# Filling products in TensorE's waits, low parts ahead of late shifts, and attention rows scaled after the powers, in an eight-core graph and expert kernel

### What does this kernel compute?

```python
for l in range(3):                       # x is layernorm(x) at the start
    si = x @ attn_w[l, :d]
    sj = x @ attn_w[l, d:]
    scores = si[:, :, None] + sj[:, None, :] + attn_b[l]
    scores = where(scores >= 0, scores, 0.2 * scores)
    scores = where(mask, scores, -inf)
    agg = einsum('bij,bjd->bid', softmax(scores), x)
    h = layernorm(x + agg, g1[l], beta1[l])
    ff = gelu(h @ W1[l] + b1[l]) @ W2[l] + b2[l]
    x = layernorm(h + ff, g2[l], beta2[l])
# then, on x + residual: two layernorms, x_attn = n @ attn_w.T + attn_b + x,
# y = gelu(x_attn @ fc1.T + fc1_b) @ fc2.T + fc2_b of the half's own expert, gelu(y @ next_w.T + next_b), + residual
```

### What does the change do?

It has four parts. TensorE gets fills, products of 512 columns into a PSUM bank that is not in use then: four after each of the third and fourth blocks of neighbour transposes in the opening, and at both borders six ahead of the last score row and five after it. VectorE takes the low parts of hidden tiles 0 and 1 of half A ahead of the shifts of half B's last two tiles, and its other work between low parts moves one place later in the first layer. ScalarE takes the norms of those two tiles behind hidden tiles 2 and 4 in place of 1 and 3. On GpSimd the attention rows of later layers are scaled after all first powers of the first layer, ahead of the doubling of the betas.

```diff
@@ gpsimd @@
                 for i in range(L):
                     step(pool.tensor_tensor(row_s[:, i, 1], row_s[:, i, 1], b2_rows_in[:, i], ALU.add))
+
+            def scaled_rows():
+
                 pool.wait_ge(later_rows_in, 16)
                 pool.wait_ge(k_dots_done, 1)
                 for i in range(1, L):
@@
                 if l == 0:
+                    scaled_rows()
                     pool.tensor_tensor(row_s[:, 0:L - 1, 3], row_s[:, 0:L - 1, 3], row_s[:, 0:L - 1, 3], ALU.add)\
                         .then_inc(betas_doubled, 1)
@@ vector @@
-                first_shift(B, 2)
-                first_shift(B, 3)
                 for k in range(KH):
                     hidden_low(A, k)
+                    if k < 2:
+                        first_shift(B, 2 + k)
                     if l and 2 <= k < (5, 6)[l - 1]:
                         split_low(next(chunks))
-                    elif l == 0 and k == 1:
+                    elif l == 0 and k == 2:
                         split_low(next(chunks))
-                    elif l == 0 and k in (3, 5):
-                        score_rows((k + 1) // 2)
+                    elif l == 0 and k in (4, 6):
+                        score_rows(k // 2)
@@ scalar @@
                     hidden(A, k)
-                    if k in (1, 3):
-                        first_norm(B, 2 + k // 2)
+                    if k in (2, 4):
+                        first_norm(B, 1 + k // 2)
@@ tensor @@
+            def fill(count):
+
+                for i in range(count):
+                    pe.matmul(g_bank[0][:, 0:U], ident16[:], nbr[:, i % 2, 0:U], start=True, stop=True)
+
@@
             for it in range(UR):
                 turn_neighbours(it)
+                if it >= 2:
+                    fill(4)
@@
                     if l and t == 1:
-                        s_rows(l, 1, 2, UR)
+                        s_rows(l, 1, 2, 3)
+                        pe.wait_ge(ff_moved, (HALVES * l - 1) * UR + 3)
+                        fill(6)
+                        s_rows(l, 1, 3, UR)
+                        fill(5)
```

### What does the profiler show before the change?

One profiled execution on the slowest core, in us unless ns is written; L12 is line 12 of the kernel. 1 busy time (PEld: TensorE's weight loads), 2 busy tenths in 40 slices (PEclk: granted clock), 3 DMA queues, 4 the chain that ended last, 5 costly groups with the idle time before them and its releaser, 6 DMA issues.

```text
span 354.6 us, 5358 instructions; the slowest of 8 cores (350.7 to 354.6 us)
## 1 busy us (share of the span) xinstructions
PE 312.2 (88%) x1790; PEld 220.5 (62%) x1790; DVE 268.1 (76%) x724; ACT 218.9 (62%) x357; POOL 207.6 (59%) x325
## 2 busy tenths in 40 slices
PE   2358999799899699989989969998999799899996
PEld 0346888268378477737737757783774575354485
DVE  3999697868899789868989968966957646936521
ACT  2787597674572376789366337677829346835832
POOL 0417487946947559756793746979978764600000
PEclk9977999989999899999999969999999899999999
DMA  7999803210120000015110002100520000000101
GB/s 179 272 271 183 270 11 97 83 59 7 54 62 0 0 2 0 1 62 177 52 45 28 0 0 70 50 1 0 168 72 1 1 2 1 0 2 0 59 2 59
DMA packets 11437, 21.28 MB, mean 60 GB/s; under 512 B 1425, under 2 KB 8081, under 8 KB 11282
## 3 DMA queue, kind: packets, MB, share of 16 engines
q1 hardware_dynamic: 11120, 20.88, 20.4%
q10 hardware_dynamic: 290, 0.07, 0.1%
HBM read 19.89 MB, written 1.05 MB: 59 GB/s over the span
## 4 chain that ended last, share of the span: by engine, by line
PE 40%; DVE 23%; POOL 22%; issue 6%; ACT 6%; DMA 2%; DVEq 0%; POOLq 0%; ACTq 0%
PE ff L1333 8%; POOL rstd L325 7%; PE agg L1269 7%; PE agg L1309 6%; PE work L1309 6%; DVE prob L581 5%; PE ff L1379 4%; DVE junk L497 4%; POOL prob L352 4%; POOL var_e L324 3%; POOL h L361 2%; POOL h L362 2%; PE work L1359 2%; DVE h L613 2%; PE agg L1392 2%
## 5 line engine op out<-in xcount | busy, mean ns | idle before, releaser
L1269 PE MATMUL agg<-X,prob 128*128 128x257 f32 x288 | 71.7, 401 | 6.0 <-ACT prob L995 4.6
L1333 PE MATMUL ff<-w2s,prob 128*128 128x256 f16 x576 | 66.3, 276 | 3.0 <-DVE prob L636 3.0
L1269 PEld LDWEIGHTS agg<-X,prob 128*128 128x128 f32 x288 | 55.6, 199 | 15.9 <-ACT prob L995 8.2
L352 POOL TENSOR_TENSOR prob<-prob,nbr_t 128x512 f32<-128x512 f32 x43 | 51.1, 1208 | 22.8 <-DVE prob L581 22.8
L1333 PEld LDWEIGHTS ff<-w2s,prob 128*128 128x128 f16 x576 | 56.5, 99 | 11.5 <-DVE prob L636 3.8
L1309 PE MATMUL work<-inT,w1s 128*128 128x512 f16 x192 | 47.5, 390 | 8.3 <-DVE prob L636 7.7
L948 ACT ACTIVATE h<-h,shift,rstd 128x256 f32<-128x256 f32 x48 | 27.5, 596 | 34.3 <-POOL shift L333 27.2
L324 POOL TENSOR_TENSOR var_e<-mv,eps_row 128x1 f32<-128x1 f32 (+1 forms) x66 | 17.3, 263 | 48.7 <-DVE mv L667 23.3
L1309 PE MATMUL agg<-inT,w1s 128*128 128x512 f16 x192 | 44.1, 379 | 0.0
L325 POOL TENSOR_TENSOR rstd<-var_e,neg_half 128x1 f32<-128x1 f32 (+1 forms) x66 | 38.9, 589 | 5.2
L995 ACT ACTIVATE prob<-prob,s 128x512 f32<-128x512 f32 x48 | 33.5, 716 | 13.2 <-POOL prob L352 12.6
(11 more groups left out here) (149 smaller groups left out, 553.4 us busy)
## 6 DMA issues: line engine op xcount, KB each, us to landing
chunk<-in_w SPq DMA_DIRECT2D x20, 512.0 KB, 4.4
prob<-in_adj SPq DMA_DIRECT2D x8, 512.0 KB, 13.6
row_s<-in_rows SPq DMA_DIRECT2D x1, 1536.0 KB, 26.0
h<-in_x SPq DMA_DIRECT2D x2, 512.0 KB, 6.4
nbr<-in_x SPq DMA_DIRECT2D x2, 512.0 KB, 4.0
attn_row<-in_attn_rows SPq DMA_DIRECT2D x1, 512.0 KB, 26.6
out<-nbr_t SPq DMA_DIRECT2D x2, 256.0 KB, 2.1
out<-nbr_t SPq DMA_DIRECT2D x4, 128.0 KB, 1.9
```

What stands on the lines that cost most here:

```text
L352: pool.tensor_tensor(prob[:, 1 - half, t], prob[:, 1 - half, t], nbr_t[:, t, half * U:(half + 1) * U], ALU.subtract)\
L1269: ins = pe.matmul(sum_bank[half][r][:, 0:D + 1], prob[:, 1 - half, t, r * P:(r + 1) * P], X[:, t, :], start=(t == 0 or bool(near) and t == ...
L1333: ins = pe.matmul(ff[r % 2][:, 0:D], hid[:, k, i, r * P:(r + 1) * P], w2s[:, slot, j, k], start=(k == 0 and i + j == 0), stop=(k == KH - 1 ...
```

### How fast was the old version?

| | us |
|---|---|
| median of 3 runs | 355.77 |
| lowest, highest | 355.61, 355.98 |
| the profiled execution's own time | 356.39 |
| span of its slowest core (core 1) | 354.6 |
| spans of all cores | 350.7 to 354.6 |

### Faster or slower?

The kernel now needs 2.4% less time.

The changed kernel takes 347.11 us (median of 4 runs, 346.74 to 347.70) against 355.69 us for the kernel before in the same comparison (355.31 to 355.98). The ratio is 0.9761, 95% interval 0.9744 to 0.9778: 7.9 to 9.1 us less. Times and ratios here leave out executions in which the cores of one die showed a lower clock and ran some per cent longer. The profiled execution has spans of 342.4 to 345.0 us by core, where those of before were 350.7 to 354.6.

A forecast was written before the change was run, and what follows sets the result against it. One chain passing between engines bounds the kernel; TensorE, 88% busy, counts through its gaps and the clock after them. Gains 2.3 + 0.8 + 2.0 + 1.5 + 0.7 = 7.3 us, a little taken off: 349.0 us, range 346.0 to 352.5.

The forecast's parts named there:

- the two mechanisms: Low part ahead removes TensorE's wait in the first layer's hidden products; fills in idle stretches hold its clock at layer borders.
- the first term of the sum: First layer's hidden products: with the low part ahead, the 2.35 us wait goes and the clock holds; 2.3 us.
- the last: Opening: fills leave a gap of about 2 us, after which the clock may fall anyway; 0.7 us.
- Borders: Fills in the idle stretches hold TensorE's clock: 2.0 us at the second border, 1.5 us at the first.
- the step that failed: First layer's hidden products: ScalarE's alternating passes set the pace once the wait goes, so 2.3 us, not 4.
- Two later layers: Hidden products of the two later layers: the same wait at 0.4 us each, 0.8 us together.
- The other side: Fills at half clock, 0.43 us each, delay last score row and transposes about 1 us per place: 357.5 us; slower 0.03.

### Why was the prediction right, and which terms were mis-sized?

The prediction was faster, 349.0 us with a range of 346.0 to 352.5; it was 347.11 us. The direction, the two mechanisms and the range held; the first term of the sum was far too small, and the last had nothing behind it. The forecast gain was 6.8 us and the measured one 8.6; nearly all of the difference is the first term, and the errors of the other terms nearly cancel, which is luck.

**The main cause.** The change makes the kernel 8.6 us faster by two things, each of which pays when it is alone: the wait of 2.35 us and the low clock after it are gone in the first layer (3.95 us on the slowest core), and TensorE keeps its higher clock through both layer borders (1.10 and 2.08 us). The new orders on VectorE, ScalarE and GpSimd, without fills, gave 0.9825 of the kernel before (6.2 us): they let the fifth hidden product of half A in the first layer start without its wait of 2.35 us. The fills, without the new orders, gave 0.9884 (4.1 us): they keep TensorE at its higher clock through the two layer borders. Both together gave 0.9761.

**Borders: right.** I had said that 11 fills of 0.21 us hold the clock at the second border for 2.0 us, and for 1.5 us at the first. Granted clock was 0.58 between 205 and 210 us in the kernel before, that is, mostly at 1.2 GHz instead of 2.4, after two waits of 1.85 and 1.54 us. With the fills it is 1.00 throughout the border, the aggregation behind them takes 2.00 us instead of 3.80, and the border 17.85 us instead of 19.92: 2.07 us. The first border, whose low stretch was shorter, gave 1.10 us on core 1, from 18.96 to 17.86, and 1.2 us in the mean of the eight cores, so 1.5 was somewhat much. The Trainium skill, TensorE: Matmul & The Clock Gate, section "What's actually happening", says that a gate passes half of the clock pulses to TensorE when it has been idle and all when it has been busy; by that rule, the trace agrees, with 3.80 us for eight products at a granted clock of half and 2.00 at full. That fills do it, and not the moved orders, is shown by the run without them: the second border was again at 19.2 to 19.9 us on all eight cores, and the first at 18.9 to 19.9 on five of eight. The fills came with a wait that guards their bank; that wait without fills was not run, but the last score row starts at the same place of the border, 5.8 us after its first aggregation, with and without them.

**First layer's hidden products: the step that failed.** I said that with the low part ahead the wait goes and the clock holds, but counted 2.3 us and not the 4 us that both add to, because ScalarE's alternating passes (gelu, high part) would then set the pace. They gave 3.95 us, from 14.58 to 10.63 us. The step that failed is that ScalarE would take back 1.7 us. In the kernel before ScalarE itself stood idle in that stretch, behind the first of the late shifts, with the third hidden product done and its gelu not begun. Its timeline on core 1 of the kernel before:

```profile
67.03 0.60 ACT L948 ACTIVATE h<-h,shift,rstd 128x256 f32<-128x256 f32 x1 [1.50 <-DVE shift L510]
67.53 0.64 ACT L1023 ACTIVATE agg<-agg,bias1s 128x512 f32<-128x512 f32 x1
```

The norm that waits 1.50 us stands ahead of the third gelu (67.53 us, 5.97 us after the stretch began). In the changed kernel that gelu starts 4.09 us after the stretch began (64.17 against 60.08), 1.9 us sooner. So the pacing engine was released earlier too, and of the 2.35 and 1.70 us only 0.1 us was lost to its pace. The parts of the 3.95 us, from runs: on five cores of the run with fills alone the wait stood at 2.37 us and the clock still held, and the stretch took 12.9 us; so the clock is 1.7 us and the order 2.26 us. Undone one at a time, the place of VectorE's shifts costs 1.6 us, that of ScalarE's norms 1.0 us and that of GpSimd's scaling 0.3 us; the later place of VectorE's other work was not undone. None of the three brings 14.58 us back, since with any one undone the clock held on all cores: with the shifts first again TensorE waited 1.70 us and then ran 12 products in 2.76 us.

**Two later layers: near in sum, wrong in each.** I gave both the same 0.4 us, 0.8 us together, and they gave 1.06. Layer 3 gave 1.21 us, as its wait before the change was 1.51 us, which I had not read; layer 2, with 0.44 us, gave nothing and lost 0.15. So the sum came near by two errors that offset each other. In layer 2 the loss comes with the norms' new place: with only the shifts put back, the stretch was still 12.04 us. A weight split stands there ahead of the fourth low part; it took 1.25 us before and takes 1.70 us now, begun 0.11 us after a multiplication of GpSimd, and TensorE waits 0.60 us ahead of its last hidden product. In layer 3 both orders are needed: with the shifts first its stretch was back at 12.46 us, and with the norms in their old place it was 12.05 us against 11.24.

**Opening: nothing to show for 0.7 us.** I expected fills there to leave a gap after which the clock may fall anyway, and that is what the trace has: an idle stretch of 2.58 us on core 1, and 3.38 us for the aggregation after it. Taking these eight fills out gave 0.9752 against 0.9761, and the aggregation was slow on four of eight cores either way. The cores' differences in the opening, 1.4 to 3.9 us within one run, hide what may be left.

**A term that the sum did not have.** In the last layer's second product TensorE waits 2.39 us ahead of 15 products, before and after. Its clock fell there on all eight cores before, where these products took 2.75 to 3.31 us, and on four in the changed kernel; on the other four it held and they took 1.81 us. That is worth 1.0 us on a core and 0.4 us in the mean. The slowest core of the traced execution was not among the four.

**The other side.** The way in which it could have been slower, fills that run at half clock and push the score row back, did not arise: on core 1 the last score row started 0.55 us after the fills had ended.

### What carries over to other kernels?

Where TensorE's clock falls in a wait that can't be shortened, products into a free bank that end before the wait does gave back the difference between both clocks in the next block, at both borders here. In the opening, where 2.58 us stood idle on core 1 between the fills and the aggregation, the clock fell again and no gain in time could be found. When an engine waits, look at whether the engine that would set the pace afterwards stands behind the same thing: here it did, and removing the wait gave 3.95 of 4.05 us. When one order is changed on several engines, undo them one at a time: here the place of two norms looked like a detail and was worth 1.0, 0.8 and 0.8 us in the three layers.

### What did the runs show of the hardware?

- Whether the clock falls in a wait is not settled by the wait alone. A wait of 2.35 us ahead of the fifth hidden product was followed by the lower clock on seven of eight cores before, and on three of eight with fills alone. At the first border, with the same waits of 1.86 and 1.54 us, it fell on all eight cores before and on five of eight with the new orders and no fills. After a wait of 2.39 us in the last layer's second product it fell on all eight cores before, on four in the changed kernel and on none with the shifts put back. After waits of 1.70 and 1.51 us it fell on none. What decides between cores with the same wait is open.
- The spans of the eight cores lay 3.9 us apart before and 2.6 us after. Most of that is there before the first hidden product, which starts 3.9 us apart before and 3.3 us after; the five stretches differ by 0.9 us between the cores before and by less than 0.1 us in the changed kernel.
- VectorE's weight split took 1.19 us where GpSimd's scaling was not beside it, and 2.08 or 2.09 us while GpSimd scaled the attention rows beside it. By the Trainium skill, SBUF — State Buffer, section "SBUF: two separate sides", VectorE with two SBUF inputs and GpSimd take one pair of ports in turn, for a whole instruction. By that rule, the trace agrees: the split grows by 0.9 us and the scaling keeps its 2.49 us, not slower by a share each. GpSimd's next instruction, of one column, took 1.17 us in place of the 0.19 of its like, and ended with the split. Core 1 of the kernel before:

```profile
64.04 2.08 DVE L645 SCALAR_TENSOR_TENSOR w2s<-chunk,w2s 128x1024 f16<-128x1024 f32 x1
...
65.00 1.17 POOL L324 TENSOR_TENSOR var_e<-mv,eps_row 128x1 f32<-128x1 f32 x1
...
66.77 0.19 POOL L324 TENSOR_TENSOR var_e<-mv,eps_row 128x1 f32<-128x1 f32 x1
```

This instruction stands on the way to the late shifts, and it took 1.15 to 1.21 us on every core of all eight runs, the changed kernel among them. Another place for that split was not tried.
